# Head order, weight buffers and the place of the weight splits in a two-head attention loop

## The edit

- The units of a pair come in the order (head 0, half 0), (head 1, half 0), (head 1, half 1), (head 0, half 1); before, the second half also began with head 0. Waits, buffers and the order of the two parts of an output tile follow.
- Of the seven query terms, the units hold 2, 3, 1, 1 instead of 2, 3, 2, 0. The transposes then follow the query terms in each unit; before, in the last unit, they came after the keys or after three or four output parts.
- The high parts of the query weights are copied one unit earlier (unit 2 instead of 3), those of the next value weights before the exponentials of unit 3 instead of behind them.
- `s_high` stands one unit later on ScalarE, before the exponentials instead of behind them.
- For the first pair, query weights are split in two halves; the first key split comes earlier on both engines. On GpSimd it now stands ahead of the two roots.
- The weight buffers lie by head halves in R.

```diff
-            return u % 2, u // 2
+            return (u + u // 2) % 2, u // 2
 # GpSimd, ahead of pair 0
             v_lo(0)
-            q_main_lo(0)
+            pool.wait_ge(q_first_hi, 1)
+            pool.tensor_tensor(qm_lo[:, 0], block(WQ)[:, 0:512], qm_hi[:, 0].bitcast(F32), ALU.subtract
+                               ).then_inc(q_first, 1)
+            k_lo(0, 0)
             for h in range(2):
...
-            k_lo(0, 0)
             pool.wait_ge(mask_ready, 1)
 # ScalarE, unit u of pair i
                     elif u == 2:
                         o_high(i)
-                    elif u == 3 and not last:
+                    if u == (3 if plain else 2) and not last:
                         q_main_high(i + 1, then_plain)
...
                     if u == 3 and last:
                         split_13(0, fd0)
+                    elif u == 3:
+                        v_high(i + 1)
                     if not first:
                         attended(i, u)
+                    if plain and (i, u) in S_STEPS[1:]:
+                        s_high(S_STEPS.index((i, u)) - 1)
                     act.wait_ge(nmx_s, i * 4 + (u + 1))
                     (exponentials of unit u)
-                    if plain and (i, u) in S_STEPS[0:4]:
-                        s_high(S_STEPS.index((i, u)))
                     if u == 3 and last:
                         split_2(0, fd0)
-                    elif u == 3:
-                        v_high(i + 1)
 # TensorE
                 def query_2():
                     pe.wait_ge(q_sum_s, q_sums(i, 2))
-                    term(PS[0], qt, 0, s_hi[2], s_lo[2])
-                    pe.wait_ge(at_lo_s, i * 4 + 1)
-                    term(PS[4], qt, 2, xT_hi[:, 2:4, HALF:T], xT_lo[:, 2:4, HALF:T])
+                    term(PS[0], qt(0), s_hi[2], s_lo[2])
+
+                def query_3():
+                    pe.wait_ge(at_lo_s, i * 4 + 2)
+                    term(PS[4], qt(2), xT_hi[:, 2:4, HALF:T], xT_lo[:, 2:4, HALF:T])
...
-                    if plain or u < 3:
-                        if u > 0 or not first:
-                            transpose_p(i, u)
+                    else:
+                        query_3()
+                    if u > 0 or not first:
+                        transpose_p(i, u)
                     if not early:
                         key(u)
-                    if not plain and u == 3 and not early:
-                        transpose_p(i, u)
...
-                    start, cut_at = (4, 6) if first and u == 0 else (0, 4 if early and not plain and u == 3 else 3)
+                    start, cut_at = (4, 6) if first and u == 0 else (0, 3)
```

More of the change, by code:

```diff
@@ L152, in gated_layers @@
         at_hi, at_lo = cut(R, 4096, 2, T), cut(R, 6144, 2, T)
-        qm_hi, qm_lo = R[:, 8192:9216], R[:, 9216:10240]
+        RW = cut(R, 8192, 2, 4096)
+        qm_hi, qm_lo = RW[:, :, 0:512], RW[:, :, 512:1024]
+        kh_hi, kh_lo = RW[:, :, 1024:1536], RW[:, :, 1536:2048]
+        w_hi = {WV: RW[:, 0, 2048:3072], WO: RW[:, 1, 2048:3072]}
+        w_lo = {WV: RW[:, 0, 3072:4096], WO: RW[:, 1, 3072:4096]}
         qt_hi, qt_lo = XN_R[:, 2048:2816], XN_R[:, 2816:3584]
-        w_hi = {WK: R[:, 12288:13312], WV: R[:, 10240:11264], WO: R[:, 14336:15360]}
-        w_lo = {WK: R[:, 13312:14336], WV: R[:, 11264:12288], WO: R[:, 15360:16384]}
         w_sum = RAW2[:, 3328:4096]
@@ L273, in gated_layers @@
         w_ready = [sem(f"w_ready{i}") for i in range(6)]
+        q_first_hi, q_first = sem("q_first_hi"), sem("q_first")
         w_sum_s = sem("w_sum_s")
@@ L316, in early_unit @@
             head, t = n // 2, n % 2
-            return 4 * (head // 2) + 2 * t + head % 2
+            return 4 * (head // 2) + 2 * t + (head + t) % 2
         def early_bank(n):
@@ L545, in q_main_lo @@
             def q_main_lo(i):
-                low(Q_MAIN, i + 1, qm_lo, block(WQ), qm_hi)
+                low(Q_MAIN, i + 1, qm_lo, block(WQ).rearrange("p (a w) -> p a w", a=2), qm_hi)
             def q_sum_lo(i):
@@ L552, in k_lo @@
                 at = slice(h * D, (h + 1) * D)
-                low(K_0 + h, k_pairs(i) + 1, w_lo[WK][:, at], block(WK)[:, at], w_hi[WK][:, at])
+                low(K_0 + h, k_pairs(i) + 1, kh_lo[:, h], block(WK)[:, at], kh_hi[:, h])
             def weight_sums(i):
@@ L590, in pair @@
                                        ALU.add).then_inc(bm_ready, 1)
+                    if u == 0 and then_plain:
+                        low(Q_MAIN, 1, qm_lo[:, 1], block(WQ)[:, 512:1024], qm_hi[:, 1])
                     if u == 0 and keys:
@@ L731, in q_main_high @@
                     act.wait_ge(w_sum_s, (i - PLAIN) * 4 + 4)
-                copy(qm_hi, block(WQ)).then_inc(w_hi_s[Q_MAIN], 1)
+                copy(qm_hi, block(WQ).rearrange("p (a w) -> p a w", a=2)).then_inc(w_hi_s[Q_MAIN], 1)
             def q_sum_high(i):
@@ L740, in k_high @@
                 act.wait_ge(ld_w[WK], k_pairs(i) * 16 + 16)
-                copy(w_hi[WK][:, at], block(WK)[:, at]).then_inc(w_hi_s[K_0 + h], 1)
+                copy(kh_hi[:, h], block(WK)[:, at]).then_inc(w_hi_s[K_0 + h], 1)
             def s_high(n):
@@ L748, in _ @@
             v_high(0)
-            q_main_high(0, plain=True)
+            act.wait_ge(ld_w[WQ], 16)
+            copy(qm_hi[:, 0], block(WQ)[:, 0:512]).then_inc(q_first_hi, 1)
+            k_high(0, 0)
             normalise(3, 0)
@@ L752, in _ @@
                 hi_T(grp(LN3_T, b), b, xT_hi)
-            k_high(0, 0)
             def split_13(n, fd=fd):
@@ L797, in pair @@
                     if u == 0:
+                        if first:
+                            copy(qm_hi[:, 1], block(WQ)[:, 512:1024]).then_inc(w_hi_s[Q_MAIN], 1)
                         if not early:
@@ L1218, in query_sums @@
                         add(4, qc, PS[4], qc)
-                    else:
+                    elif u == 2:
                         dve.wait_ge(q_done, q_count(i, 6))
                         add(5, qu, PS[0], qu)
+                        dve.wait_ge(q_sum_s, q_sums(i, 5))
+                        add(6, qd, qd, qu)
+                    else:
                         dve.wait_ge(q_done, q_count(i, 7))
-                        dve.wait_ge(q_sum_s, q_sums(i, 5))
-                        add(6, qc, PS[4], qu)
-                        add(7, qd, qd, qu)
+                        add(7, qc, PS[4], qu)
                 for u in range(4):
-                    if not plain and u < 3:
+                    if not plain:
                         query_sums(u)
@@ L1511, in attend @@
                     pe.wait_ge(at_lo_s, u - 1)
-                if h == 0:
+                if u in (1, 3):
                     pe.wait_ge(v_s, values_copied(i, V_FILLS[2 * t][1]))
@@ L1516, in attend, with output_tile @@
                 last.then_inc(pv_done, 1)
-            def output_tile(i, k, h, first=False):
+            def output_tile(i, k, part, first=False):
                 n = k + 2 if k < 6 else k - 8
-                if h == 0 and fill_bank(i, k, first) > 0:
+                h = 1 - part if n >= HB else part
+                if part == 0 and fill_bank(i, k, first) > 0:
                     bank_free(i, k, first)
@@ L1524, in output_tile @@
                 last = split_mm(PS[fill_bank(i, k, first)], at_hi[:, h, t], at_lo[:, h, t], w_hi[WO][:, w],
-                                w_lo[WO][:, w], h == 0, h == 1)
-                if h == 1:
+                                w_lo[WO][:, w], part == 0, part == 1)
+                if part == 1:
                     last.then_inc(fill_done, 1)
@@ L1532, in query @@
                     t = slice(HALF * half_, HALF * half_ + HALF)
-                    if u == 0:
+                    if first and u == 0:
+                        pe.wait_ge(q_first, 1)
+                    elif u == (1 if first else 0):
                         pe.wait_ge(w_ready[Q_MAIN], i + 1)
                     for c in range(DC):
-                        at = ((0, 1), (3, 2))[h][c // 2] * 256 + c % 2 * P
-                        last = split_mm(PS[0], qm_hi[:, at:at + P], qm_lo[:, at:at + P], xT_hi[:, c, t],
-                                        xT_lo[:, c, t], c == 0, c == DC - 1)
+                        wh, wl = (w[:, c % 2 * P:(c % 2 + 1) * P] for w in qm(((0, 1), (3, 2))[h][c // 2]))
+                        last = split_mm(PS[0], wh, wl, xT_hi[:, c, t], xT_lo[:, c, t], c == 0, c == DC - 1)
@@ L1539, in query, with qm, qt, term @@
                     last.then_inc(q_done, 1)
-                def term(ps, w, at, xh, xl):
+                def qm(n):
+                    at = slice(n % 2 * 256, n % 2 * 256 + 256)
+                    return qm_hi[:, n // 2, at], qm_lo[:, n // 2, at]
+                def qt(n):
+                    at = slice(n * 256, n * 256 + 256)
+                    return qt_hi[:, at], qt_lo[:, at]
+                def term(ps, w, xh, xl):
                     for c in range(2):
-                        col = slice(at * 256 + c * P, at * 256 + (c + 1) * P)
```

(22 more changed lines are left out.)

## What the kernel has to compute

```python
x = x + jnp.tanh(g_xattn[0]) * _L0_xattn_ref(ctx_4096, ctx_4096, _layernorm(x))
x = x + jnp.tanh(g_ffn[0]) * _L0_ffn_ref(_layernorm(x), ...)
x = x + jnp.tanh(g_xattn[1]) * _L1_xattn_ref(_layernorm(x), ctx_4096, mask, ...)   # the change is here
x = x + jnp.tanh(g_ffn[1]) * _L1_ffn_ref(_layernorm(x), ...)
# _L1_xattn_ref:
x = _rmsnorm(hidden_states, ln_weight)
h_q, h_k, h_v = ((a @ w.T).reshape(b, l, H, DH) for a, w in ((x, w_q), (key_value_states, w_k), (key_value_states, w_v)))
score = softmax(where(m, einsum('bqhd,bkhd->bhqk', h_q, h_k) + position_bias[None], -inf))
out = einsum('bhqk,bkhd->bqhd', where(m, score, 0), h_v).reshape(b, lq, H * DH) @ w_out.T
return hidden_states + out
```

## The kernel as it stood

| | before |
|---|---|
| median of 3 runs | 1152.45 us |
| the profiled execution: time, span | 1151.8 us, 1150.0 us |
| PE busy | 1117.6 us (97%), 6346 matmuls |
| DVE, ACT, POOL busy | 607.9 (53%), 445.8 (39%), 373.6 us (32%) |
| chain that ended last | PE 88%, DVE 4%, issue 4%, POOL 2%, ACT 2% |
| mean granted clock | 0.993 of 2.4 GHz |

### Its profile

The page is one execution under the profiler, slowest core; times in us unless marked ns, Lnnn a source line. Parts: engine busy times, 40 slices in busy tenths (PEclk is TensorE's granted clock), DMA queues, the critical chain, the costliest instruction groups (busy, mean ns, idle before and its releaser), DMA issues.

```text
span 1150.0 us, 18407 instructions
## 1 busy us (share of the span) xinstructions
PE 1117.6 (97%) x6346; PEld 967.5 (84%) x6346; DVE 607.9 (53%) x1602; ACT 445.8 (39%) x1077; POOL 373.6 (32%) x267
## 2 busy tenths in 40 slices
PE   9999989699999999999999999999999998999998
PEld 7788878589889888888888888888888886888886
DVE  5745744465464454343444444344443477777675
ACT  4452244243443453434343443435343345222221
POOL 4250221324434443415152433425151320222121
PEclk9999999899999999999999999999999999999999
DMA  9250101111212211201010101202010011223311
GB/s 346 95 183 19 38 10 51 47 51 56 87 50 64 96 43 45 78 23 55 23 55 23 55 23 55 74 13 68 23 55 23 28 32 74 91 107 110 110 55 73
DMA packets 26574, 74.81 MB, mean 65 GB/s; under 512 B 3872, under 2 KB 5920, under 8 KB 26416
## 3 DMA queue, kind: packets, MB, share of 16 engines
q1 hardware_dynamic: 26336, 74.38, 19.5%
q10 hardware_dynamic: 208, 0.04, 0.0%
HBM read 67.07 MB, written 7.34 MB: 65 GB/s over the span
## 4 chain that ended last, share of the span: by engine, by line
PE 88%; DVE 4%; issue 4%; POOL 2%; ACT 2%; DVEq 0%; POOLq 0%; ACTq 0%
PE psum L1338 24%; PE psum L1340 24%; PE psum L1339 24%; PE psum L1609 5%; PE psum L1515 5%; PE psum L1481 2%; POOL R L534 2%; PE psum L1355 1%; PE psum L1362 1%; ACT R L633 1%; PE psum L1460 1%; DVE XN L1159 0%; ACT RAW L830 0%; DVE stat L905 0%; DVE X L1326 0%
## 5 line engine op out<-in xcount | busy, mean ns | idle before, releaser
L534 POOL TENSOR_TENSOR R<-RAW,R 128x1024 fp32r<-128x1024 f32 (+1 forms) x70 | 143.1, 2051 | 344.8 <-ACT R L633 344.8
L1338 PE MATMUL psum<-R 128*128 128x512 f32 x404 | 163.8, 405 | 1.7 <-DVE R L894 1.4
L1182 DVE CUSTOM_DVE_ANT_0 RAW<-psum,RAW 128x128 f32<-128x128 f32 x256 | 59.2, 287 | 193.9 <-PE psum L1609 193.9
L1338 PE MATMUL psum<-R,cT 128*128 128x256 f32 x512 | 149.2, 291 | 11.1 <-POOL R L534 11.1
L1340 PE MATMUL psum<-R 128*128 128x512 f32 x404 | 158.3, 392 | 0.0
L1339 PE MATMUL psum<-R 128*128 128x512 f32 x404 | 158.0, 391 | 0.0
L1340 PE MATMUL psum<-R,cT 128*128 128x256 f32 x512 | 145.5, 284 | 0.0
L1339 PE MATMUL psum<-R,cT 128*128 128x256 f32 x512 | 145.5, 284 | 0.0
L588 POOL TENSOR_TENSOR RAW<-RAW 128x512 f32<-128x512 f32 x64 | 82.5, 1290 | 170.8 <-DVEq L1187 170.8
L633 ACT ACTIVATE R<-RAW 128x1024 fp32r<-128x1024 f32 (+2 forms) x127 | 99.1, 799 | 98.9 <-DVE RAW L1306 64.6
L1136 DVE SCALAR_TENSOR_TENSOR X<-psum,gate,X 128x512 f32<-128x512 f32 x128 | 92.7, 744 | 82.5 <-PE psum L1340 82.3
(11 more groups left out here) (177 smaller groups left out, 2223.1 us busy)
## 6 DMA issues: line engine op xcount, KB each, us to landing
RAW<-in_weights SPq DMA_DIRECT2D x59, 512.0 KB, 4.2
RAW<-in_words SPq DMA_DIRECT2D x11, 773.0 KB, 4.5
RAW<-in_scales SPq DMA_DIRECT2D x11, 768.0 KB, 5.8
k_early<-kst SPq DMA_DIRECT2D x20, 256.0 KB, 2.1
kst<-k_early SPq DMA_DIRECT2D x20, 256.0 KB, 2.8
kraw<-in_weights SPq DMA_DIRECT2D x10, 256.0 KB, 3.7
RAW<-in_ctxT SPq DMA_DIRECT2D x4, 512.0 KB, 6.6
RAW<-in_ctx SPq DMA_DIRECT2D x1, 2048.0 KB, 13.5
```

Of the source, the lines that this page charges most:

```text
L534: pool.tensor_tensor(lo, raw, hi.bitcast(F32), ALU.subtract).then_inc(w_ready[part], 1)
L1182: dve.tensor_tensor_reduce(S2[:, b, :], sc[:, b, :], bm[u % 2][:, b, :], 1.0, LOWEST, ALU.add, ALU.max, u_max[:, b:b + 1]).then_inc(max_s, 1)
L1338: pe.matmul(o, wh, mh, start=first, stop=False)
```

## A guess before measuring

TensorE was taken to bound the kernel, with gains only where it idles: 8.4 + 2.7 + 2.7 + 2.8 + 4.7 + 0.9 = 22 us, less 2 us for reappearing waits, giving 1132 us, between 1127 and 1140.

## On the chip

The edit saved 2.2% of the run time.

The changed kernel takes 1127.23 us (median of 4 runs, 1126.67 to 1127.76) against 1152.89 us for the kernel before on the same chip: ratio 0.9778, 95% interval 0.9761 to 0.9794, or 25.7 us less. The profiled execution has a span of 1124.9 us against 1150.0.

What follows compares the result with a forecast made beforehand.

Steps and rivals of the forecast that it cites:

- the value weights (8.4 us): Pair 1: TensorE's longest wait, ending with the low part of the value weights, was to go, 8.4 us.
- the scores (2.7): Pairs 0 and 1: scores waiting on a ScalarE copy behind a copy of an input sum were to stop waiting, 2.7 us.
- one more (0.9): Pair 0: one more wait of TensorE was to give about 0.9 us.
- the half clock: After idle stretches TensorE ran at 1.2 GHz: 1.7 us on 18 matmuls, about 3 us in two other dips, to be gained.
- The wait before pair 0's first key: Before pair 0's first key: TensorE's 2.8 us wait was to go, as the key split now precedes the roots.
- 2.7 us of waits for value weights at the start of pairs 3 to 5: Start of pairs 3 to 5: 2.7 us were to go because the value split comes earlier.
- Inside the steady pairs it never waits: Steady pairs: TensorE never waits there, so reordering the same matmuls can gain only in pairs 0, 1 and starting 3 to 5.
- The other side: Unit 3: transposes follow one query term, about 6.7 us of work against 6.45; 1.5 us short in 14 pairs loses 21 us.
- the 2 us taken off: Deduction of 2 us from the summed gain, for waits that reappear behind VectorE's sums.

## Review

### Why the prediction was right, and where its steps missed

The prediction was 1132 us (1127 to 1140), 20 us less than before; the kernel takes 1127.23 us, 25.7 us less. The way and the main mechanism were right, and the time lies at the low end of the range. The main cause of the gain is ScalarE's queue: copies of input sums, splits of weights (the copies of their high parts) and the copies that TensorE needs stand in one line, and one that waits holds all behind it. With only four instructions moved in the kernel before, on ScalarE the copies of the input sums and the splits of the value and of the query weights, on GpSimd the first key's low part, and TensorE's program untouched, it went from 1151.78 to 1125.31 us, 27.3 us less by the ratio. Likewise by the ratio, the copies of the input sums moved alone gave 14.7 us, the split of the query weights alone 5.9 us and the split of the value weights alone 4 us. The low part of the first key, moved together with three instructions that act only later, shortened the stretch to pair 0's scores by 4.7 us.

This agrees with the Trainium skill, PSUM — Partial Sum Buffer, Engine vs sequencer instructions: the queues of ScalarE, VectorE and GpSimd are strictly first in, first out. The traces agree: with the value split alone moved ahead, ScalarE stood idle 8.66 us in front of a copy of an input sum, and the query copy next in line ran only behind it, while TensorE waited 4.86 us for that copy.

Point by point:

- *In pairs 0 and 1 the waits go for the value weights (8.4 us), the scores (2.7) and one more (0.9), and with them the half clock.* Right. I had about 15 us here; the stretch went from 109.73 to 93.39 us, 16.3 less. I said that the value split goes ahead and the sum's copy comes later, without saying which counts. It is the copy: moved alone it gave 14.9 us in this stretch, the value split alone 4.7, and what they gain together is less than their sum.
- *The wait before pair 0's first key, 2.8 us, and its clock dip go.* Right: with the key's low part moved ahead of the second half of the roots, and three ScalarE copies that act later, the stretch to pair 0's scores went from 152.84 to 148.17 us, and the granted clock from 145 to 150 us from 0.70 to 1.00.
- *2.7 us of waits for value weights at the start of pairs 3 to 5 go, since the value split comes earlier.* Wrong cause and size. The query split moved alone, with the value split in its old place, removed these waits and 3.35 us in pairs 2 to 5: GpSimd's subtraction for the query weights no longer falls on VectorE's negated row maximum, which takes 0.17 us instead of 1.29, so the exponentials and the value split behind them come 1.05 us sooner. The changed kernel kept only 1.2 us of the 3.35.
- *"Inside the steady pairs it never waits".* This step failed, and it is most of the gain that was not forecast: pairs 6 to 14 went from 470.88 to 467.40 us, and the query split moved alone gave all of it. In each, the scores of unit 3 started about 0.27 us late and their row took 1.15 us for 1.05 elsewhere, because the key copy stood behind the query split on ScalarE. The list of waits has no entry for it. I read an empty list and 97% busy as no wait; the longer row, once in every pair, was there to see.
- *The other side: in unit 3 the transposes come right behind one query term, with a margin of about 0.3 us behind the division.* In pairs 6 to 14 this held: the division ends 6.45 us behind the start of unit 2's scores, and the transposes start after 6.77 us. In pairs 2 to 5 the mechanism came true at a small size: the two low parts of GpSimd, now back to back, hold VectorE's negated maximum for 2 us, the division ends after 7.26 us and the transposes wait 0.39 us. The margin was read in a late pair, where GpSimd has nothing to do at that time. It cost most of the 2.5 us by which these pairs are longer than in the kernel with only the four instructions moved. That this is near the 2 us taken off for waits that reappear behind VectorE's sums is luck: no such wait shows.
- *Not foreseen:* 1.4 us lost behind the last pair to TensorE's clock, see below, and 0.7 us gained ahead of 82 us, where nothing was changed.

The head order, the products as 2, 3, 1, 1 and the head halves of the buffers gave no gain of time that the runs show. With the new buffers the first key's low part is ready at 120.6 us, in the kernel with the four instructions moved at 140.9; but from the same point at 82 us to pair 0's scores both kernels take 65.3 us, so the earlier split gains nothing more. None of the three was tried alone.

### What to carry to other kernels

When an engine works its queue in order, look for the instruction in it that waits on a slow producer, and see what stands behind it: try such a copy one step later, when its input is there by the trace, before moving anything on the bottleneck engine. An empty list of waits and a busy share near 100% don't mean that the bottleneck is fed: compare the durations of the same row in each unit and the start-to-start distance at its borders, since 0.4 us in each of nine pairs was 3.5 us. And if transposes or the like are moved forward, read the slack in every kind of pair, also where another engine can slow their producer.

### What the hardware showed beyond that

VectorE's operation on 128 x 4 elements (`u_nmx`, the negated row maximum) takes 0.17 us. When it starts during a GpSimd operation on SBUF that outlasts it, it ends within 0.05 us of that one: it took 2.19 us in pairs 2 to 5 after the change, and in the kernel before 1.29 us in unit 3 of pairs 2 to 5 and 0.76 us in unit 3 of pairs 6 to 14, each time behind a subtraction for a low part. The Trainium skill, SBUF — State Buffer, SBUF: two separate sides, says that VectorE in a two-port mode and GpSimd exclude each other for a whole instruction on a port pair that they share; the traces of both kernels agree, though none shows the mode of the instruction.

The same idle time can cost clock or not. Behind the last pair, TensorE is busy 7.43 of 10 us in both kernels; in the kernel before it stayed at full clock, after the change it fell to 1.2 GHz in that stretch (granted clock 0.50 from 945 to 947 us). Busy time by stretch, before and after:

```profile
965.00:975.00 10.00, 7.43 (x38) 5.51 (x37) 6.86 (x12) 6.37 (x11) 0.00 (x0) 1.00 0.01 2
```

```profile
939.00:949.00 10.00, 7.43 (x32) 5.54 (x32) 6.87 (x12) 6.36 (x11) 0.00 (x0) 0.83 0.02 4
```

It got through 32 matmuls instead of 38. The stretch from pair 15 to the end took 247.65 to 247.91 us in the three traces with this dip and 246.29 to 246.58 in the three without, whatever the kernel. So 1.4 us of difference between two profiles can lie in a part that no edit touched.
